# Layer norm, banded attention and a wide MLP on eight cores: which tiles a DMA transposes, and when the last inputs are asked for

## What was changed

Tiles 6, 7 and 8 join those that a DMA transposes, and their TensorE transposes and ScalarE copies go. SP's queue no longer waits for the last input before its transposes; the small constants are asked for behind the transpose of tile 11. Inputs 10 to 16 are asked for one by one, each behind a refining step on GpSimd. The Newton step goes from five GpSimd instructions to three, and on VectorE from three behind ScalarE's result to two. Three of ScalarE's first 1/sqrt steps sit elsewhere among its copies.

```diff
--- before.py
+++ after.py
@@ -46,7 +46,10 @@
           (0, 512, 256), (1, 512, 256), (2, 512, 256), (3, 0, 256), (3, 256, 256), (3, 512, 256),
           (0, 768, 256), (1, 768, 256), (2, 768, 256), (3, 768, 256)]
 
-XT = 9
+XT = 6
+LX = 10
+LOADS_BEHIND = {6: (10,), 7: (11,), 8: (12,), 9: (13,), 10: (14,), 11: (15,), 12: (16,)}
 
 NP = 5
 NSLOT = 6
@@ -65,7 +68,7 @@
 
 
 
-ROOT_BEHIND = {16: 7, 17: 8, 19: 9, 20: 10, 21: 11, 22: 12, 23: 13, 25: 14, 26: 15, 27: 16}
+ROOT_BEHIND = {16: 7, 17: 8, 18: 9, 20: 10, 21: 11, 22: 12, 24: 13, 25: 14, 26: 15, 28: 16}
 
 
 def groups_of(t):
@@ -149,14 +152,13 @@
         @block.sync
         def _(sync):
             sync.dma_start(xin(0)[:, :], xp[0:128, :]).then_inc(s_x[0], 16)
-            sync.wait_ge(s_x[6], 16)
-            sync.dma_start(small_sb[:, :], small[:, :]).then_inc(s_small, 16)
-            sync.wait_ge(s_x[NT - 1], 16)
             for t in range(XT, NT):
                 sync.wait_ge(s_xn, t + 1)
                 sync.dma_start_transpose(
                     xn.rearrange("p (c n) -> p c n", c=8)[:, :, t * 128:(t + 1) * 128],
                     xntm[t % NSLOT][:, :]).then_inc(s_xd[t - XT], 16)
+                if t == 11:
+                    sync.dma_start(small_sb[:, :], small[:, :]).then_inc(s_small, 16)
             sync.wait_ge(s_wout, 16)
             sync.dma_start(b2_sb[:, :], b2t[:, :]).then_inc(s_b2, 16)
 
@@ -188,7 +190,7 @@
             load_win(2)
             load_x(4)
             load_win(3)
-            for t in range(5, NT):
+            for t in range(5, LX):
                 load_x(t)
 
             g.iota(g0[:, :], pattern=[[-1, GW]], base=REACH[3], channel_multiplier=1,
@@ -197,21 +199,20 @@
             def root(t):
 
                 r, q, ve1 = rs[:, t:t + 1], nw[:, t:t + 1], ve[:, t:t + 1]
+                done = 2 * (t - NP)
                 g.wait_ge(s_r0, t + 1)
-                done = 4 * (t - NP)
-                g.tensor_scalar(ve1, mv[:, 2 * t + 1:2 * t + 2], float(np.float32(EPS)), None,
-                                op0=ALU.add).then_inc(s_step, 1)
-                g.tensor_tensor(q, r, r, op=ALU.mult).then_inc(s_step, 1)
+                g.tensor_scalar(ve1, mv[:, 2 * t + 1:2 * t + 2], float(np.float32(EPS)), -0.5,
+                                op0=ALU.add, op1=ALU.mult).then_inc(s_step, 1)
+                g.wait_ge(s_step, done + 1)
+                g.tensor_scalar(q, ve1, r, r, op0=ALU.mult, op1=ALU.mult).then_inc(s_step, 1)
                 g.wait_ge(s_step, done + 2)
-                g.tensor_tensor(q, q, ve1, op=ALU.mult).then_inc(s_step, 1)
-                g.wait_ge(s_step, done + 3)
-                g.tensor_scalar(q, q, -0.5, 1.5, op0=ALU.mult, op1=ALU.add).then_inc(s_step, 1)
-                g.wait_ge(s_step, done + 4)
-                g.tensor_tensor(r, r, q, op=ALU.mult).then_inc(s_root, 1)
+                g.tensor_scalar(r, q, 1.5, r, op0=ALU.add, op1=ALU.mult).then_inc(s_root, 1)
 
             for t in range(NP, NT):
                 root(t)
+                for u in LOADS_BEHIND.get(t, ()):
+                    load_x(u)
             g.wait_ge(s_xd[NT - 1 - XT], 16)
             g.dma_start(wout_sb.rearrange("p (c n) -> p c n", c=8),
                         woutt.rearrange("(c p) n -> p c n", p=128)).then_inc(s_wout, 16)
@@ -404,25 +405,22 @@
                 v.bn_stats(st6[t % 2][:, 0:6], xin(t)[:, 0:512])
                 v.bn_stats(st6[t % 2][:, 6:12], xin(t)[:, 512:1024])
                 v.drain()
-                if t >= NP:
-                    v.bn_aggr(mv[:, 2 * t:2 * t + 2], st6[t % 2][:, :]).then_inc(s_var, 1)
-                    return
-                v.bn_aggr(mv[:, 2 * t:2 * t + 2], st6[t % 2][:, :])
-                v.drain()
-                v.tensor_scalar(ve[:, t:t + 1], mv[:, 2 * t + 1:2 * t + 2], float(np.float32(EPS)),
-                                None, op0=ALU.add).then_inc(s_var, 1)
+                v.bn_aggr(mv[:, 2 * t:2 * t + 2], st6[t % 2][:, :]).then_inc(s_var, 1)
 
             def normalise(t):
                 r, q = rs[:, t:t + 1], nw[:, t:t + 1]
                 if t >= NP:
                     v.wait_ge(s_root, t - NP + 1)
                 else:
+                    v.drain()
+                    v.tensor_scalar(ve[:, t:t + 1], mv[:, 2 * t + 1:2 * t + 2], float(np.float32(EPS)), -0.5,
+                                    op0=ALU.add, op1=ALU.mult)
+                    v.drain()
                     v.wait_ge(s_r0, t + 1)
-                    v.scalar_tensor_tensor(q, r, ve[:, t:t + 1], r, op0=ALU.mult, op1=ALU.mult)
+                    v.tensor_scalar(q, ve[:, t:t + 1], r, r, op0=ALU.mult, op1=ALU.mult)
                     v.drain()
-                    v.tensor_scalar(q, q, -0.5, 1.5, op0=ALU.mult, op1=ALU.add)
-                    v.drain()
-                    v.tensor_mul(r, r, q)
+                    v.tensor_scalar(r, q, 1.5, r, op0=ALU.add, op1=ALU.mult)
                     v.drain()
                 if NSLOT <= t < XT + NSLOT:
                     v.wait_ge(s_xt, t - NSLOT + 1)
@@ -480,10 +478,7 @@
             def rstd(t):
                 r = rs[:, t:t + 1]
                 sc.wait_ge(s_var, t + 1)
-                if t >= NP:
-                    sc.activation(r, mv[:, 2 * t + 1:2 * t + 2], AF.Ln, bias=eps_sb[:, 0:1])
-                else:
-                    sc.activation(r, ve[:, t:t + 1], AF.Ln)
+                sc.activation(r, mv[:, 2 * t + 1:2 * t + 2], AF.Ln, bias=eps_sb[:, 0:1])
                 sc.drain()
                 sc.activation(r, r, AF.Exp, scale=-0.5).then_inc(s_r0, 1)
 
```

## What the kernel has to compute

```python
def _layernorm(x, axis=-1, eps=1e-5):
    m = jnp.mean(x, axis=axis, keepdims=True)
    v = jnp.var(x, axis=axis, keepdims=True)
    return (x - m) / jnp.sqrt(v + eps)

# x: (4, 4096, 1024) f32, 8 heads of 128, width 4096
xn = _layernorm(x, axis=-1)
x = x + attn(xn, input_weights, output_weight) + ffn(xn, w1, b1, w2, b2)

# attn: probs depend on the positions alone
v = (xn @ input_weights.T).reshape(B, L, H, pd).transpose(0, 2, 1, 3)
probs = inv_norm * jnp.exp(-0.5 * ((k - q - offs) / stds) ** 2)
attended = jnp.einsum('hqk,bhkd->bhqd', probs, v)
attn = attended.transpose(0, 2, 1, 3).reshape(B, L, D) @ output_weight.T
# ffn
h = jax.nn.relu(jnp.einsum('bsd,dw->bsw', xn, w1) + b1)
ffn = jnp.einsum('bsw,wd->bsd', h, w2) + b2
```

## The kernel as it stood

| what | before |
|---|---|
| device time, median of 3 (us) | 597.16 (596.87 to 597.37) |
| the profiled execution's own time (us) | 594.79 |
| its span, slowest core (us) | 593.2 |
| TensorE busy | 583.0 us, 98% |
| VectorE / ScalarE / GpSimd busy | 28% / 23% / 12% |
| granted TensorE clock, every core | 1.000 |
| chain that ended last | PE 96%, DMA 3%, POOL 1% |

### Profiler output for the unedited kernel

The page is one execution under the profiler, slowest core; times in us unless marked ns, Lnnn a source line. Parts: engine busy times, 40 slices in busy tenths (PEclk is TensorE's granted clock), DMA queues, the critical chain, the costliest instruction groups (busy, mean ns, idle before and its releaser), DMA issues.

```text
span 593.2 us, 7817 instructions; the slowest of 8 cores (592.5 to 593.2 us)
## 1 busy us (share of the span) xinstructions
PE 583.0 (98%) x3012; PEld 283.2 (48%) x3012; DVE 163.3 (28%) x272; ACT 138.7 (23%) x239; POOL 70.3 (12%) x111
## 2 busy tenths in 40 slices
PE   6899999999999999999999999999999999999998
PEld 5754474544444444444444444444444444444444
DVE  5678044443003021211212030303121221203033
ACT  2565550100330302122120303030212112130300
POOL 8034000796200000000000000000000000000000
PEclk9999999999999999999999999999999999999999
DMA  8995768740592002804500072090000000212034
GB/s 174 253 319 108 93 122 101 117 69 0 73 174 38 0 2 27 101 15 53 90 1 0 1 97 46 2 141 1 2 0 1 0 1 1 90 54 106 36 124 161
DMA packets 26420, 41.42 MB, mean 70 GB/s; under 512 B 9616, under 2 KB 9872, under 8 KB 26384
## 3 DMA queue, kind: packets, MB, share of 16 engines
q0 software_dynamic: 12752, 29.36, 29.1%
q1 hardware_dynamic: 13632, 11.56, 6.6%
HBM read 51.40 MB, written 8.39 MB: 101 GB/s over the span
## 4 chain that ended last, share of the span: by engine, by line
PE 96%; DMA 3%; POOL 1%; issue 0%; DVE 0%; DVEq 0%; POOLq 0%
PE pb L350 37%; PE pb L331 37%; PE pb L312 9%; PE pb L274 9%; DMA win_sb<-wint 3%; PE pb L294 2%; PE pb L258 0%; POOL acc L174 0%; POOL win_sb L177 0%; DVE acc L476 0%; POOL i L183 0%; DVEq L475 0%; POOLq L77 0%
## 5 line engine op out<-in xcount | busy, mean ns | idle before, releaser
L350 PE MATMUL pb<-w2p,hid 128*128 128x512 bf16 (+1 forms) x1032 | 223.5, 377 | 0.0
L331 PE MATMUL pb<-xn,w1p 128*128 128x512 bf16 x1024 | 223.5, 379 | 0.0
L476 DVE TENSOR_TENSOR acc<-pb,acc 128x512 f32<-128x512 f32 x129 | 88.6, 687 | 353.1 <-PE pb L350 353.1
L564 ACT ACTIVATE hid<-pb,small_sb 128x512 bf16<-128x512 f32 x128 | 88.0, 687 | 368.6 <-PE pb L331 368.6
L350 PEld LDWEIGHTS pb<-w2p,hid 128*128 128x128 bf16 x1032 | 101.1, 98 | 120.1
L331 PEld LDWEIGHTS pb<-xn,w1p 128*128 128x128 bf16 x1024 | 100.0, 98 | 121.0
L274 PE MATMUL pb<-win_sb,xn 128*128 128x512 bf16 (+1 forms) x336 | 60.8, 338 | 1.9 <-ACT xn L492 0.9
L312 PE MATMUL pb<-wout_sb,att 128*128 128x512 bf16 x256 | 55.6, 379 | 0.0
L274 PEld LDWEIGHTS pb<-win_sb,xn 128*128 128x128 bf16 x336 | 32.2, 98 | 27.4 <-issue 2.7
L312 PEld LDWEIGHTS pb<-wout_sb,att 128*128 128x128 bf16 x256 | 25.0, 98 | 29.8
L241 POOL TENSOR_TENSOR acc<-acc,b_sb 128x1024 f32<-128x1024 f32 x16 | 37.2, 2348 | 6.1 <-DVE acc L445 6.1
(11 more groups left out here) (40 smaller groups left out, 88.7 us busy)
## 6 DMA issues: line engine op xcount, KB each, us to landing
w1p<-w POOLq DMA_DIRECT2D x4, 2048.0 KB, 25.7
w2p<-w POOLq DMA_DIRECT2D x4, 2048.0 KB, 19.5
out<-acc SPq DMA_DIRECT2D x31, 256.0 KB, 2.0
acc<-xp POOLq DMA_DIRECT2D x15, 512.0 KB, 24.4
win_sb<-wint POOLq DMA_DIRECT2D x4, 512.0 KB, 15.4
wout_sb<-woutt POOLq DMA_DIRECT2D x1, 2048.0 KB, 17.2
acc<-xp SPq DMA_DIRECT2D x1, 512.0 KB, 4.1
xh<-xp POOLq DMA_DIRECT2D x1, 512.0 KB, 31.9
```

The lines of the kernel that those rows point to most:

```text
L331: mm = pe.matmul(pb[4 + g1 % 4][:, :], w1p[p % 2][:, col:col + 128], xn[:, dc * TOK + c * 512:dc * TOK + (c + 1) * 512], start=(dc == 0), ...
L350: mm = pe.matmul(pb[g2 % 4][:, 0:n], hid[i % 2][:, b * 512 + tt * 128:b * 512 + (tt + 1) * 128], w2p[p % 2][:, b * 1024 + col:b * 1024 + c ...
L476: v.tensor_tensor(dst, pb[g2 % 4][:, 0:n], dst, op=ALU.add).then_inc(s_fin, 1)
L564: sc.activation(hid[i % 2][:, b * 512:(b + 1) * 512], pb[4 + g1 % 4][:, :], AF.Relu, bias=small_sb[:, blk:blk + 1]).then_inc(s_relu, 1)
```

## On the chip

The edit cost 1.0% of the run time.

| what | before | after |
|---|---|---|
| device time, median (us) | 597.26 | 603.70 |
| ratio to before, 95% interval | | 1.0103 [1.0085, 1.012] |
| span of the profiled execution, fastest and slowest core (us) | 592.5 and 593.2 | 592.5 and 601.9 |

The change makes the kernel 1.0% slower, about 6 us. Some executions run in a slower state of the chip: the ratios, and the times of the kernel before that stand with the experiments, leave them out, while each median of this table has one of five in it (without it 597.21 and 603.52 us). The eight cores, alike before, now end between 592.5 and 601.9 us, and the slowest sets the time. Which core that is changes: in four executions it was core 3, 6, 7 and 1.

The account below looks back on a forecast made before the run. TensorE, busy 98% of the span, was taken to bound the kernel; removing three groups of transposes, 1.35 us, with no late tile gave 597.16 - 1.35 = 595.8 us, range 595.3 to 597.0.

Parts of the forecast that it names:

- TensorE's list bounds the kernel and loses 1.35 us: From 22.49 us on, TensorE's work sets the time; 24 transposes, three groups of 0.45 us, leave it: 1.35 us less.
- a load in flight costs a transpose 1.6 us: DMA transposes of tiles 6 and 7: 3.1 us plus 1.6 for a load, landing at 39.6 and 43.1 us, just in time.
- later tiles have more slack: Transposes of tiles after 6 and 7 were claimed to have more time to spare before TensorE wants them; no size given.
- each late load there some 4 us before its statistics: Inputs asked for behind each refining step on GpSimd were claimed to arrive some 4 us before their tile's statistics.
- The way to the other side: Transposes' small packets alternate with loads' large ones; tile 6 lands near 43 us, TensorE waits 3.0 us: 598.8 us; slower 0.08.

## Looking back

### Why the prediction was wrong

**The main cause.** The change lets DMA transposes and input loads be in flight at the same time, which the kernel before kept apart by a wait on SP's queue for the last input. Together they slow each other down: on the slowest core the transposes' landing went from a median of 3.2 us to 8.5 (at most 15.8), four of them stopped TensorE for 6.7 us, and the kernel went from 597.26 to 603.70 us. Either part of the change undone alone keeps the loss, because either leaves an overlap: with all loads at the start again the kernel took 1.0163 of the time before, with tiles 6 to 8 back on TensorE 1.0094. Taking one of the two partners away removes the waits: with all tiles transposed by TensorE the late loads stopped it for at most 0.3 us on any core (1.0069, of which 1.006 is the eight more groups of TensorE transposes), and with a sixteenth of the late bytes the transposes landed in a median of 3.1 us and, on six of eight cores, TensorE ran through the values from tile 5 on without a break.

**That TensorE's list bounds the kernel and loses 1.35 us: right.** With the late loads' bytes taken away, TensorE went from tile 4's second half to the attention in 43.17 us against 44.51 before, 1.34 us less. In the changed kernel the gain is there too, under a larger loss.

**That a load in flight costs a transpose 1.6 us: the step that failed.** The prediction took the pace of ten loads in a row, 1.6 us each, as the most that a load could add to a transpose's 3.1 us. So a transpose would land 4.7 us after its issue, tiles 6 and 7 at 39.6 and 43.1 us, just before TensorE wants them. On the slowest core tile 6 took 4.5 us, as reckoned, but tile 7 took 5.7: its values began at 44.3 us, after a wait of 1.1 us. From there it grew: tiles 8 to 11 took 8.5, 10.5, 12.7 and 15.8 us. The prediction priced each transpose by itself; on one queue they line up behind each other, landing 4.3 to 6.1 us apart while loads were in flight, where TensorE takes a tile every 3.45 us. The load is not only served before the transpose, it is slowed by it: asked for late it lands in a median of 5.9 to 7.5 us on the eight cores beside transposes (up to 15.0), and in a median of 4.0 to 5.8 us without (up to 8.0).

**That later tiles have more slack: wrong.** The longest waits are at the later tiles (1.13, 1.50, 1.51 and 2.60 us in that order). The chain of the slowest core shows why: a slow load holds up its tile's statistics (5.89 us), a slow transpose holds SP's queue (2.96 us for one issue) and lands late. The prediction also had each late load there some 4 us before its statistics; on this core VectorE waited for six of the seven, 5.1 us for the last. The slack was read from a trace in which loads and transposes never met.

**The way to the other side.** The prediction named packets of both kinds taking turns, with tile 6 landing near 43 us and 598.8 us in all, and gave slower 0.08. The direction was right; it was not one late tile but one after another. The Trainium skill (DMA: Bandwidth & Descriptors, section Issuing engines are not separate DMA queues) says that transfers started by ScalarE, SyncE or GpSimd run on the same 16 DMA engines and interleave. The trace agrees that they share them: from 50 to 58 us on the slowest core, packets of GpSimd's queue were open for 59.0% and those of SP's queue for 66.7% of the 16 engines' time. It shows more than taking turns: in that stretch the engines moved 159 GB/s at a DMA share of 1.27, where loads alone before had moved 324 GB/s at 0.97 (same core, 34 to 42 us), and transposes alone, with all loads put back at the start, 274 GB/s at 1.23. How the two hold each other up inside an engine, no run here shows.

**What the waits cost beyond themselves.** On the slowest core the span grew by 9.1 us (592.8 to 601.9): 7.4 us of waits in the values stage (6.7 for transposes, 0.7 for a ScalarE copy), less 1.35 for the removed transposes, plus about 1.7 for the clock, which was granted at 0.57 for the 4 us behind the longest wait (4 x 0.43). That makes 7.8; about 0.8 more is the refilling at five breaks (a block of 16 matmuls takes 3.61 us by itself and 3.45 in a row), and 0.4 us lies in the first part of the attention, where TensorE now waits once, 0.2 us, for VectorE (10.69 us against 10.29). The remaining 0.1 us is not accounted for. Single waits of 0.7 us for a ScalarE copy also stand in the runs with one partner taken away, on one core each, so that one is not put down to the overlap. The prediction counted no fall of the clock.

### What to carry to other kernels

A wait that looks idle, here a queue that starts its transposes only when the last load has landed, may be what keeps two kinds of transfers apart; before it is taken away, find a stretch of the trace in which both are in flight, and where there is none, treat the landing times as unknown and give "slower" its chance. Slack read from separate transfers does not hold for overlapping ones, and a chain load, statistics, transpose, values passes a delay on to the next tile. And read an experiment by the stage it is meant for: two totals here were spoilt by their own edits, and the stage still gave the answer.

### What the runs showed of the hardware

- DMA transposes of 128x1024 bf16 land in a median of 3.1 to 3.2 us after issue with no load in flight (at most 5.2), and up to 15.8 us beside 512 KB loads, lined up behind each other 4.3 to 6.1 us apart; the loads then take up to 15.0 us, against 8.0 us at most where no transpose is in flight. The issue on SP's queue is held as well, up to 7.0 us.
- The same program spreads with that over the cores: 592.5 us on one, with 0.8 us of waits for a transpose, and 601.9 us on another, with 6.7 us.
- VectorE's 128x1024 f32 to bf16 normalisation took 8.45 us beside GpSimd's clearing of tiles (seven, 6.5 us in all), against 0.81 us alone.
- In the changed kernel the cores of one die were granted a clock of 0.81 for a stretch of the output projection, though TensorE was busy without a break; before it was 1.00 there. Here core 4 before and after the change, 57 matmuls in 12 us and 47:

```profile
122.00:134.00 12.00, 12.00 (x57) 5.48 (x56) 4.84 (x7) 0.00 (x0) 11.43 (x6) 1.00 0.22 41
122.00:134.00 12.00, 12.00 (x47) 5.00 (x46) 4.15 (x6) 0.00 (x0) 10.80 (x5) 0.81 0.14 23
```

What brought that fall is open. It lies on cores that were not the slowest, so it does not set the measured time of that execution.
